# Cross attention of a decoder layer: TensorE's program laid out flat over 16 sequences, and the order of three steps changed on ScalarE, VectorE and GpSimd

## The chip, the cores and the metric

One Trainium2 chip, one core. The metric is the device time of one execution in microseconds (us); of several runs the median is given. TensorE works out all matrix products, ScalarE (ACT), VectorE (DVE) and GpSimd (POOL) prepare operands and evaluate softmax, SyncE (SP) issues the loads and stores. Each engine has a program of its own; semaphores tie them together.

## The reference, cut to what matters

Three residual blocks in float32: self-attention on 16 sequences of 56 tokens, cross attention from these tokens to a context of 1500 rows a sequence, and a mixture of low-rank experts. The change touches cross attention alone:

```python
hidden_states = jnp.concatenate([context, latents], axis=1)      # 16 x (1500 + 56) x 512
q = (latents @ Wq).reshape(b, q_len, 4, 8, 128)                  # 4 key heads, 8 query heads each
k = (hidden_states @ Wk).reshape(b, kv_len, 4, 128)
v = (hidden_states @ Wv).reshape(b, kv_len, 4, 128)
scores = jnp.einsum('bqhgd,bkhd->bhgqk', q, k) * scale
attn = jax.nn.softmax(scores, axis=-1)
out = jnp.einsum('bhgqk,bkhd->bqhgd', attn, v).reshape(b, q_len, 4096)
return out @ Wo
```

## The kernel before, in words

Four stages follow each other: self-attention (`sa`), the query projection (`qp`), cross attention (`ca`), and the output projection with the experts (`oe`). Every float32 operand of a matmul is kept as two parts, a high part (rounded, written by ScalarE) and a low part (the value less its high part, by VectorE or GpSimd), and a product is three matmuls, `mm3` (L84 to L88). That is why nearly every matmul of the profile has line L86, L87 or L88; the tiles tell them apart.

In cross attention the work goes sequence by sequence, and in a sequence by four *periods*, j = 0 to 3, one for each key head. The 1556 keys are 13 chunks (c), twelve of 128 and one of 20. The scores of a head are 448 columns wide: 8 query heads by 56 tokens. A period j of TensorE has two halves. In the first, the weighted sums of the head before (`weighted`, into `ca_out`) alternate with the scores of this head (`scores`, into `ca_bank`). In the second, new operands are projected: in even periods the values of two heads, in six banks (`values`, n = 0 to 5 for the other engines), in odd periods the keys of two heads, in eight banks (`keys`, n = 0 to 7; `ca_bank` as well). In between stand `turn_max`, which transposes the key maxima, `wide_max`, which spreads them over the partitions, and `turn_sum` for the sums of the weights. In period 3 the keys belong to the next sequence, so the next sequence's context has to be split by then.

The other engines do these things for each period, in an order written out by hand:

- ScalarE: `scores_out` (L1013) copies each chunk of scores out; `exponentials` (L1019) takes a part of four chunks (the last part one chunk); `high_weights` (L1031) rounds a pair of chunks of weights; `high_kv` (L1003 for keys, L1006 for values) rounds a projected bank; `high_ctx` (L997) rounds one of four groups of the next sequence's context, groups 0 and 1 in period 2, groups 2 and 3 in period 3.
- VectorE: `key_max` (L1110), `row_max` (L1115), `shift` (L1121, scores less their maximum), `low_kv` (L1097, L1101), `low_weights` (L1142), `row_sum` and `divide`.
- GpSimd: `sums` (L968, L971), one addition for each chunk of weights, and `low_ctx` (L959), the low part of a context group in four instructions.
- SyncE: queries, context groups and stores (L883 to L918). Two raw buffers hold four groups, so the load of group 2 waits for `low_ctx(0)` and the load of group 3 for `low_ctx(1)`. Behind the load of group 3 stand a small load of 56 tokens (L890) and the queries for the next period.

Five PSUM banks serve scores and projections in turn: `scores(j, 0)` after an even period waits for `low_kv` of n = 5, and `scores_out` waits for the sum over the same chunk one period before, since it overwrites the weights. Each engine runs its list in order, so an instruction that waits holds up all behind it.

On every engine the first and the last of the 16 sequences are written out, and a hardware loop covers the 14 between them (`sequences`, in `cross_attention`); in the loop, the values waited for are worked out from the loop's register (`need`, L97 to L105).

Of the kernel before, what the change touches and what calls it, by code (L numbers as in the profile page):

```python
# [28 lines left out]
NB, T, S_CTX = 16, 56, 1500  # L29
# [780 lines left out]
def cross_attention(nc, split, ident, ctx_dram, xn2T, q_dram, vt_dram, oT_dram, inv_dram):  # L810
# [8 lines left out]
    with ExitStack() as stack:  # L819
# [133 lines left out]
        @block.gpsimd  # L953
        def _(pool):
            def low_ctx(unit, g):
                for c in range(DC):
                    need(pool, c_hi, unit, CX, g * DC + c + 1)
                    s = group_cols(g)
                    nc.gpsimd.tensor_tensor(clo[:, c, s], craw[:, g % 2, c, 0:GW[g]], chi[:, c, s].bitcast(F32),  # L959
                                            ALU.subtract).then_inc(c_lo, 1)  # L960

            def sums(unit, j, part):
                for c in PARTS[part]:
                    w = CW[c]
                    need(pool, exp_ok, unit, NJ * NPART, j * NPART + part + 1)
                    if c == 1:
                        need(pool, st_ps, unit, NJ, j)
                        nc.gpsimd.tensor_tensor(su[:], pr[:, 0], pr[:, 1], ALU.add).then_inc(sum_ok, 1)  # L968
                    elif c > 1:
                        need(pool, sum_ok, unit, NJ * NMAX, j * NMAX + c - 1)  # L970
                        nc.gpsimd.tensor_tensor(su[0:w], su[0:w], pr[0:w, c], ALU.add).then_inc(sum_ok, 1)  # L971

            def run(unit, first, last):
                for j in range(NJ):
                    if j == NJ - 1 and not last:
                        low_ctx(unit, 3)
                    for part in range(NPART):
                        sums(unit, j, part)
                        if j == 2 and not last and part == 1:
                            low_ctx(unit, 0)  # L980
                            low_ctx(unit, 1)
                    if j == 2 and not last:
                        low_ctx(unit, 2)

            blanks(pool, 8, m.sem("pool_blanks"))
            nc.gpsimd.memset(vtail[:].bitcast(F32), 0.0).then_inc(zero_ok, 1)
            nc.gpsimd.memset(ptail[:].bitcast(F32), 0.0).then_inc(zero_ok, 1)
            sequences(pool, run)

        @block.scalar  # L990
        def _(act):
            def high_ctx(unit, g):
                per = 32 + 16 * (g % 2)
                need(act, raw_in[g % 2], unit, per, per if g >= 2 else 16)
                need(act, kv_ps, unit, KV_BATCH, KV_FROM[3] + min(group_chunks(g)[-1] // 2 + 1, NV))
                for c in range(DC):
                    nc.scalar.activation(chi[:, c, group_cols(g)], craw[:, g % 2, c, 0:GW[g]], ACT.Copy).then_inc(c_hi, 1)  # L997

            def high_kv(unit, j, n):
                need(act, kv_ps, unit, KV_BATCH, KV_FROM[j + 1] + n + 1)  # L1000
                if j % 2:
                    g, h = n // 2, n % 2
                    nc.scalar.activation(khi[:, h, group_cols(g)], bank[:, kv_bank(j, n), 0:GW[g]], ACT.Copy).then_inc(kv_hi, 1)  # L1003
                else:
                    out = vhi[:, 2 * n:2 * n + 2].rearrange("p c d -> p (c d)")
                    nc.scalar.activation(out, bank[:, kv_bank(j, n), 0:2 * WC], ACT.Copy).then_inc(kv_hi, 1)  # L1006

            def scores_out(unit, j, c):
                w = CW[c]
                need(act, s_ps, unit, CHUNKS, j * NCH + c + 1)  # L1010
                need(act, lo_ok, unit, NJ * NPAIRS, (j - 1) * NPAIRS + c // 2 + 1)
                need(act, sum_ok, unit, NJ * NMAX, (j - 1) * NMAX + max(c, 1))
                nc.scalar.activation(pr[0:w, c], bank[0:w, c % NBANK, 0:NQ], ACT.Copy).then_inc(s_out, 1)  # L1013

            def exponentials(unit, j, part):
                c0, c1 = PARTS[part][0], PARTS[part][-1] + 1
                w = CW[c0]
                need(act, sub_ok, unit, NJ * NPART, j * NPART + part + 1)
                nc.scalar.activation(pr[0:w, c0:c1], pr[0:w, c0:c1], ACT.Exp).then_inc(exp_ok, 1)  # L1019

            def high_weights(unit, j, p):
                c = 2 * p
                need(act, exp_ok, unit, NJ * NPART, j * NPART + c // PART + 1)
                if p == NPAIRS - 1:
                    need(act, pv_ok, unit, CHUNKS, j * NCH)
                    for row in range(2):
                        nc.scalar.activation(ptail[row * TAIL_ROWS:row * TAIL_ROWS + TAIL], pr[0:TAIL, c], ACT.Copy).then_inc(hi_ok, 1)
                else:
                    free = j * NCH + PAIRS[p - RING][-1] if p >= RING else (j - 1) * NCH + PAIRS[latest(NPAIRS - 1, RING, p)][-1]
                    need(act, pv_ok, unit, CHUNKS, free + 1)  # L1030
                    nc.scalar.activation(pth[:, pair_slots(p)], pr[:, c:c + 2], ACT.Copy).then_inc(hi_ok, 1)  # L1031

            def period(unit, j, before, after, last):
                ctx_next = not last
                for c in range(NCH):
                    p = c // 2 + RING
                    if before and c % 2 == 0 and p < NPAIRS:
                        high_weights(unit, j - 1, p)
                    scores_out(unit, j, c)
                    if j == NJ - 1 and ctx_next and c == NCH - 1:  # L1040
                        high_ctx(unit, 2)
                if j % 2 == 0:
                    for n in range(NV):
                        if after:
                            high_kv(unit, j, n)
                        if n == 1:
                            exponentials(unit, j, 0)
                            high_weights(unit, j, 0)
                        if n == 2:
                            exponentials(unit, j, 1)  # L1050
                            high_weights(unit, j, 1)
                        if n == 3:
                            exponentials(unit, j, 2)
                            exponentials(unit, j, 3)
                            if j == 2 and ctx_next:
                                high_ctx(unit, 0)
                        if n == 4:
                            high_weights(unit, j, 2)
                        if n == 5 and j == 2 and ctx_next:
                            high_ctx(unit, 1)  # L1060
                else:
                    for n in range(NK):
                        if after:
                            high_kv(unit, j, n)
                        if n == 1 and j == NJ - 1 and ctx_next:
                            high_ctx(unit, 3)
                        if n == 2:
                            exponentials(unit, j, 0)
                            high_weights(unit, j, 0)
                        if n == 3:  # L1070
                            exponentials(unit, j, 1)
                            high_weights(unit, j, 1)
                        if n == 4:
                            exponentials(unit, j, 2)
                            exponentials(unit, j, 3)
                        if n == 5:
                            high_weights(unit, j, 2)

            def run(unit, first, last):
                for j in range(NJ):  # L1080
                    period(unit, j, not (first and j == 0), not (last and j == NJ - 1), last)

            for n in range(NK):
                high_kv((-1, 0), NJ - 1, n)
            act.wait_ge(zero_ok, 2)
            sequences(act, run)
            for p in range(RING, NPAIRS):
                high_weights(LAST, -1, p)

        @block.vector  # L1090
        def _(dve):
# [60 lines left out]
            def period(unit, j, before, after):  # L1152
# [7 lines left out]
                if j % 2 == 0:  # L1160
# [10 lines left out]
                        divide(unit, j)  # L1171
                    low_weights(unit, j, 0)
                    low_kv(unit, j, 3)
                    low_kv(unit, j, 4)
                    low_weights(unit, j, 1)
                    low_kv(unit, j, 5)
                    low_weights(unit, j, 2)
                else:
# [37 lines left out]
        def _(pe):  # L1216
# [113 lines left out]
            for n in range(NK):  # L1330
                if n >= NBANK:
                    kv_free((-1, 0), NJ - 1, n)
                keys((-1, 0), NJ - 1, n)
            sequences(pe, run)
            for c in range(NCH):
                weighted(LAST, 0, c)
            turn_sum(LAST, 0)
# [449 lines left out]
```

## Time and profile before

| | |
|---|---|
| time, median of 3 runs | 2932.36 us (2923.56 to 2932.73) |
| the profiled execution | 2926.87 us, span 2925.1 us |
| granted TensorE clock, mean | 0.987 |
| PE busy (matmuls) | 2786.4 us, 95% of the span, 16380 matmuls |
| PEld busy (weight loads) | 2552.5 us, 87% |
| DVE busy | 2107.8 us, 72% |
| ACT busy | 1683.4 us, 58% |
| POOL busy | 1585.9 us, 54% |

The span is what the profile covers; the execution's own time is 1.8 us more. PE are the matmuls, PEld the loads of their stationary operand, which run ahead of the matmuls. The end of a matmul in the profile is modelled and overlaps the next one, so the distance between two starts says more than the busy time: 0.21 us for 448 columns in the rows below. An idle time in brackets stands with the instruction that ended it and with what released it; "issue" means that no semaphore shows there. Cross attention runs from about 368 to 2640 us of the span.

### The profile page before, as it was taken

How to read it: one execution, taken by the hardware profiler on the slowest of the kernel's cores; microseconds unless marked ns; L12 is line 12 of the kernel's file. 1: busy time of each engine (PE TensorE's matmuls, PEld its weight loads, DVE VectorE, ACT ScalarE, POOL GpSimd, SP SyncE). 2: the span in 40 equal slices, each digit the busy share in tenths (PEclk: the TensorE clock that was granted, in tenths of full speed). 3: DMA queues.
4: the chain of work that ended last, by engine and by line, in shares of the span. 5: the costliest groups of instructions: out<-in, count | busy, mean ns of one | idle time of the engine just before them, and what ended most of it. 6: DMA issues, size and time to landing. Idle time of an engine off the chain costs nothing. (4 is left out here: it accounts for less than half of the span.)

```text
span 2925.1 us, 51547 instructions
## 1 busy us (share of the span) xinstructions
PE 2786.4 (95%) x16380; PEld 2552.5 (87%) x16380; DVE 2107.8 (72%) x2611; ACT 1683.4 (58%) x2581; POOL 1585.9 (54%) x1161
## 2 busy tenths in 40 slices
PE   8989999999999999999999999999999999987999
PEld 6769888999898989898989899989899999975877
DVE  4622358888887888787878788878888888882344
ACT  2322446676666666666666666666666667662321
POOL 1222327575757575757575757575666657552230
PEclk9989999999999999999999999999999999998999
DMA  2146612222222222222122213131212212114521
GB/s 83 42 157 250 219 44 48 52 49 56 52 50 49 49 49 49 49 49 49 50 50 54 50 48 72 26 78 31 68 44 54 48 50 48 32 22 156 202 71 47
DMA packets 296558, 200.87 MB, mean 69 GB/s; under 512 B 226828, under 2 KB 266348, under 8 KB 295292
## 3 DMA queue, kind: packets, MB, share of 16 engines
q1 hardware_dynamic: 281328, 161.94, 21.4%
q10 hardware_dynamic: 14172, 32.51, 3.0%
q8 instruction: 152, 2.49, 0.4%
q0 software_dynamic: 816, 3.19, 0.3%
q14 instruction: 90, 0.74, 0.1%
HBM read 143.48 MB, written 50.97 MB: 66 GB/s over the span
## 5 line engine op out<-in xcount | busy, mean ns | idle before, releaser
L971 POOL TENSOR_TENSOR ca_keysum<-ca_keysum,ca_weights 128x448 f32<-128x448 f32 (+1 forms) x704 | 1055.6, 1499 | 60.0 <-POOL ca_keysum L971 0.4
L1013 ACT ACTIVATE ca_weights<-ca_bank 128x448 f32<-128x448 f32 (+1 forms) x832 | 449.9, 541 | 299.2 <-PE ca_bank L88 209.6
L1142 DVE TENSOR_TENSOR ca_weights_lo<-ca_weights,ca_weights_hi 128x896 fp32r<-128x896 f32 x384 | 564.6, 1481 | 31.5 <-ACT ca_weights_hi L1031 31.3
L1110 DVE TENSOR_TENSOR ca_keymax<-ca_bank,ca_keymax 128x448 f32<-128x448 f32 (+1 forms) x704 | 437.6, 622 | 132.5 <-ACT ca_weights L1013 112.3
L968 POOL TENSOR_TENSOR ca_keysum<-ca_weights 128x448 f32<-128x448 f32 x64 | 74.2, 1160 | 754.0 <-ACT ca_weights L1019 752.5
L1121 DVE TENSOR_TENSOR ca_weights<-ca_weights,ca_max_wide 128x1792 f32<-128x1792 f32 (+1 forms) x256 | 419.1, 1658 | 77.5 <-PE ca_max_wide L1290 77.5
L86 PE MATMUL ca_bank<-split_w_hi,split_ctx_hi 128*128 128x256 f32 x1536 | 440.9, 287 | 3.9 <-DVE ca_keymax L1110 1.5
L88 PE MATMUL ca_bank<-split_w_hi,split_ctx_lo 128*128 128x256 f32 x1536 | 431.3, 281 | 0.0
L87 PE MATMUL ca_bank<-split_w_lo,split_ctx_hi 128*128 128x256 f32 x1536 | 430.2, 280 | 0.0
L1031 ACT ACTIVATE ca_weights_hi<-ca_weights 128x896 fp32r<-128x896 f32 x384 | 364.3, 949 | 72.3 <-PE ca_out L88 54.5
L86 PE MATMUL ca_bank<-split_ctx_hi,split_w_hi 128*128 128x384 f32 (+1 forms) x1024 | 354.7, 346 | 9.7 <-DMA ca_ident<-ident 8.1
L1019 ACT ACTIVATE ca_weights<-ca_weights 128x1792 f32<-128x1792 f32 (+1 forms) x256 | 354.7, 1413 | 5.0 <-DVE ca_weights L1121 5.0
L88 PE MATMUL ca_bank<-split_ctx_hi,split_w_lo 128*128 128x384 f32 (+1 forms) x1024 | 348.6, 340 | 0.0
L87 PE MATMUL ca_bank<-split_ctx_lo,split_w_hi 128*128 128x384 f32 (+1 forms) x1024 | 347.8, 340 | 0.0
L86 PE MATMUL ca_bank<-ca_q_hi,ca_k_hi 128*128 128x448 f32 (+1 forms) x832 | 306.3, 368 | 21.4 <-DVE ca_v_lo L1101 18.8
L959 POOL TENSOR_TENSOR split_ctx_lo<-split_ctx_raw,split_ctx_hi 128x384 fp32r<-128x384 f32 (+1 forms) x240 | 309.7, 1324 | 18.7 <-ACT split_ctx_hi L997 18.7
L88 PE MATMUL ca_bank<-ca_q_hi,ca_k_lo 128*128 128x448 f32 (+1 forms) x832 | 305.6, 367 | 0.0
L86 PE MATMUL ca_out<-ca_weights_hi,ca_v_hi 128*128 128x448 f32 x768 | 283.4, 369 | 23.3 <-issue 13.0
L86 PEld LDWEIGHTS ca_bank<-split_w_hi,split_ctx_hi 128*128 128x128 f32 x1536 | 288.9, 188 | 18.8 <-DVE ca_keymax L1110 18.8
L87 PE MATMUL ca_bank<-ca_q_lo,ca_k_hi 128*128 128x448 f32 (+1 forms) x832 | 305.0, 367 | 0.0
L87 PEld LDWEIGHTS ca_bank<-split_w_lo,split_ctx_hi 128*128 128x128 f32 x1536 | 290.2, 189 | 0.0
L88 PEld LDWEIGHTS ca_bank<-split_w_hi,split_ctx_lo 128*128 128x128 f32 x1536 | 289.0, 188 | 0.0
(177 smaller groups left out, 5250.2 us busy)
## 6 DMA issues: line engine op xcount, KB each, us to landing
split_ctx_raw<-ctx SPq DMA_DIRECT2D x45, 768.0 KB, 4.9
q<-qp_q_stage_hi ACTq DMA_DIRECT2D x32, 448.0 KB, 2.5
q<-qp_q_stage_lo ACTq DMA_DIRECT2D x32, 448.0 KB, 2.7
ca_q_hi<-q SPq DMA_DIRECT2D x64, 224.0 KB, 3.4
ca_q_lo<-q SPq DMA_DIRECT2D x64, 224.0 KB, 3.8
ca_inv_wide<-inv SPq DMA_DIRECT2D x64, 224.0 KB, 3.6
oT<-ca_out_stage SPq DMA_DIRECT2D x64, 224.0 KB, 2.8
oe_o_raw<-oT SPq DMA_DIRECT2D x32, 448.0 KB, 3.4
```

Of the source, the lines that this page charges most:

```text
L86: nc.tensor.matmul(out, a[0], b[0], start=start, stop=False)
L87: nc.tensor.matmul(out, a[0], b[1], start=False, stop=False)
L88: return nc.tensor.matmul(out, a[1], b[0], start=False, stop=stop)
L959: nc.gpsimd.tensor_tensor(clo[:, c, s], craw[:, g % 2, c, 0:GW[g]], chi[:, c, s].bitcast(F32), ALU.subtract).then_inc(c_lo, 1)
L968: nc.gpsimd.tensor_tensor(su[:], pr[:, 0], pr[:, 1], ALU.add).then_inc(sum_ok, 1)
L971: nc.gpsimd.tensor_tensor(su[0:w], su[0:w], pr[0:w, c], ALU.add).then_inc(sum_ok, 1)
L1013: nc.scalar.activation(pr[0:w, c], bank[0:w, c % NBANK, 0:NQ], ACT.Copy).then_inc(s_out, 1)
L1019: nc.scalar.activation(pr[0:w, c0:c1], pr[0:w, c0:c1], ACT.Exp).then_inc(exp_ok, 1)
L1031: nc.scalar.activation(pth[:, pair_slots(p)], pr[:, c:c + 2], ACT.Copy).then_inc(hi_ok, 1)
L1110: nc.vector.tensor_tensor(mx[0:w], bank[0:w, c % NBANK, 0:NQ], pr[0:w, 0] if c == 1 else mx[0:w], ALU.max).then_inc(max_ok, 1)
L1121: nc.vector.tensor_tensor(pr[0:w, c0:c1], pr[0:w, c0:c1], wide[0:w, 0:NQ].unsqueeze(1).broadcast_to([w, c1 - c0, NQ]), ALU.subtract).then_ ...
L1142: nc.vector.tensor_tensor(ptl[:, s], pr[:, c:c + 2], pth[:, s].bitcast(F32), ALU.subtract).then_inc(lo_ok, 1)
```

## The change: one program without a loop, and three reorders

TensorE's program of cross attention calls `run` 16 times with constant sequence numbers, so that all waits are on constants and no branch is left in it. ScalarE, VectorE, GpSimd and SyncE keep their loops. In even periods ScalarE takes the exponentials of a part ahead of the value copy `high_kv` of the same step, not behind it; `high_weights` and `high_ctx(0)` stay behind the copy. In even periods VectorE does `low_weights(1)` ahead of `low_kv(4)`. In period 2 GpSimd does `low_ctx(1)` after the sums of all four parts, not after those of the second.

```diff
 GpSimd, run:
                         if j == 2 and not last and part == 1:
                             low_ctx(unit, 0)
-                            low_ctx(unit, 1)
                     if j == 2 and not last:
+                        low_ctx(unit, 1)
                         low_ctx(unit, 2)
 ScalarE, period, even j:
                     for n in range(NV):
-                        if after:
-                            high_kv(unit, j, n)
                         if n == 1:
                             exponentials(unit, j, 0)
-                            high_weights(unit, j, 0)
                         if n == 2:
                             exponentials(unit, j, 1)
-                            high_weights(unit, j, 1)
                         if n == 3:
                             exponentials(unit, j, 2)
                             exponentials(unit, j, 3)
-                            if j == 2 and ctx_next:
-                                high_ctx(unit, 0)
+                        high_kv(unit, j, n)
+                        if n == 1:
+                            high_weights(unit, j, 0)
+                        if n == 2:
+                            high_weights(unit, j, 1)
+                        if n == 3 and j == 2 and ctx_next:
+                            high_ctx(unit, 0)
 VectorE, period, even j:
                     low_weights(unit, j, 0)
                     low_kv(unit, j, 3)
+                    low_weights(unit, j, 1)
                     low_kv(unit, j, 4)
-                    low_weights(unit, j, 1)
                     low_kv(unit, j, 5)
                     low_weights(unit, j, 2)
 TensorE:
-            sequences(pe, run)
+            for b in range(NB):
+                run((b - 1, 1), b == 0, b == NB - 1)
```

`after` is true in every even period, so its going changes nothing.

## Rows read from the trace of the kernel before

**Rows 1.** Windows of TensorE: length, PE busy (matmuls), granted clock, DMA share, GB/s
```profile
399.00:539.00 140.00, 136.61 (x834) 1.00 0.18 45
```

**Rows 2.** Waits of the weight loads: us in total, times, longest us
```profile
PEld ca_max_wide L1285 <- issue: 23.6, 14, 1.7
PEld ca_out L86 <- issue: 17.2, 13, 1.6
```

**Rows 3.** Timeline of TensorE where a sequence begins: start us, us, instruction, idle before
```profile
521.67 0.37 PE L86 MATMUL ca_out<-ca_weights_hi,ca_v_hi 128*128 128x448 f32 x1
521.88 0.36 PE L87 MATMUL ca_out<-ca_weights_lo,ca_v_hi 128*128 128x448 f32 x1
...
804.04 0.47 PE L86 MATMUL ca_out<-ca_weights_hi,ca_v_hi 128*128 128x448 f32 x1 [1.25 <-issue]
...
943.58 0.34 PE L88 MATMUL ca_bank<-split_ctx_hi,split_w_lo 128*128 128x404 f32 x1
945.16 0.47 PE L86 MATMUL ca_out<-ca_weights_hi,ca_v_hi 128*128 128x448 f32 x1 [1.24 <-issue]
```

**Rows 4.** Timeline of TensorE, period 3 of one sequence, and period 1 of the next
```profile
909.17 0.48 PE L86 MATMUL ca_bank<-ca_q_hi,ca_k_hi 128*128 128x448 f32 x1 [1.07 <-DVE ca_v_lo L1101]
...
923.31 0.37 PE L88 MATMUL ca_bank<-ca_q_hi,ca_k_lo 128*20 128x448 f32 x1
923.81 0.44 PE L86 MATMUL ca_bank<-split_ctx_hi,split_w_hi 128*128 128x384 f32 x1
...
927.55 0.65 PE L1285 MATMUL ca_max_wide<-ca_ident,ca_keymax 128*112 128x128 f32 x4 [1.38 <-DVE ca_keymax L1110]
...
981.08 0.47 PE L86 MATMUL ca_bank<-ca_q_hi,ca_k_hi 128*128 128x448 f32 x1 [0.28 <-DVE ca_v_lo L1101]
```

**Rows 5.** Timeline of ScalarE, periods 2 and 3, and into the next sequence
```profile
895.58 0.60 ACT L1006 ACTIVATE ca_v_hi<-ca_bank 128x512 fp32r<-128x512 f32 x1 [3.08 <-PE ca_bank L88]
...
907.08 0.57 ACT L1006 ACTIVATE ca_v_hi<-ca_bank 128x512 fp32r<-128x512 f32 x1
...
921.23 0.55 ACT L1013 ACTIVATE ca_weights<-ca_bank 128x448 f32<-128x448 f32 x1 [1.98 <-POOL ca_keysum L971]
...
930.72 1.82 ACT L997 ACTIVATE split_ctx_hi<-split_ctx_raw 128x404 fp32r<-128x404 f32 x4
933.27 0.49 ACT L1003 ACTIVATE ca_k_hi<-ca_bank 128x384 fp32r<-128x384 f32 x1 [0.72 <-PE ca_bank L88]
...
943.96 0.51 ACT L1003 ACTIVATE ca_k_hi<-ca_bank 128x404 fp32r<-128x404 f32 x1 [0.80 <-PE ca_bank L88]
946.70 0.96 ACT L1031 ACTIVATE ca_weights_hi<-ca_weights 128x896 fp32r<-128x896 f32 x1 [2.23 <-PE ca_out L88]
```

**Rows 6.** Timeline of VectorE, period 2
```profile
892.29 2.02 DVE L1121 TENSOR_TENSOR ca_weights<-ca_weights,ca_max_wide 128x1792 f32<-128x1792 f32 x1 [1.12 <-PE ca_max_wide L1290]
...
906.36 0.69 DVE L1101 TENSOR_TENSOR ca_v_lo<-ca_bank,ca_v_hi 128x512 fp32r<-128x512 f32 x1 [2.92 <-ACT ca_v_hi L1006]
906.97 1.54 DVE L1142 TENSOR_TENSOR ca_weights_lo<-ca_weights,ca_weights_hi 128x896 fp32r<-128x896 f32 x1
908.44 0.68 DVE L1101 TENSOR_TENSOR ca_v_lo<-ca_bank,ca_v_hi 128x512 fp32r<-128x512 f32 x1
```

**Rows 7.** Timeline of GpSimd, periods 2 and 3
```profile
907.52 12.56 POOL L959 TENSOR_TENSOR split_ctx_lo<-split_ctx_raw,split_ctx_hi 128x384 fp32r<-128x384 f32 x8
920.04 6.08 POOL L971 TENSOR_TENSOR ca_keysum<-ca_keysum,ca_weights 128x448 f32<-128x448 f32 x5
927.18 3.95 POOL L959 TENSOR_TENSOR split_ctx_lo<-split_ctx_raw,split_ctx_hi 128x384 fp32r<-128x384 f32 x4 [1.06 <-ACT split_ctx_hi L997]
```

**Rows 8.** Timeline of SyncE's queue, period 2: issues alone
```profile
921.20 0.55 SPq L890 DMA_DIRECT2D split_ctx_raw<-xn2T  x1
```

**Rows 9.** DMA issues: count, size of one, median us from issue to landing
```profile
split_ctx_raw<-xn2T SPq DMA_DIRECT2D x15, 112.0 KB, 4.3
```

**Rows 10.** The page's DMA queues: packets, MB, share of 16 engines
```profile
q8 instruction: 152, 2.49, 0.4%
```

## The prediction

> **What bounds the kernel now.** I looked first at TensorE over one sequence of cross attention: matmuls fill 136.61 of 140.00 us at granted clock 1.00 [rows 1], so a gain has to come out of what is left between them, or out of nothing. Next, the waits of its weight-load half [rows 2], since a weight load shows an idle stretch from the end of the load before it, while a matmul's modelled end hides part of it. Two entries there stand on lines that the change touches: 13 waits of 1.32 us (17.2 / 13) before the weighted sums `ca_out`, put down to "issue", no semaphore; and 14 of 1.69 us (23.6 / 14) before the transposes of the key maxima. The timeline shows where they lie. The 13 are the loop's back edges: after the last key matmul at 943.58, the first weighted matmul starts at 945.16, 1.24 us idle, with no releaser. At 521.67, where the flat first sequence enters the loop, the same matmul has no idle before it [rows 3]. The others are fixed places in each sequence [rows 4]: 1.07 us before the scores of j=3, an extra 0.30 before its first keys (923.31 to 923.81, where 0.20 is the step), and 1.38 before its `turn_max`. Between these places TensorE runs almost without a gap, so what is taken out of one of them arrives at the end, unless a later wait takes it back. Last I followed the three other engines through j=2 and j=3 [rows 5 to 7], and SyncE's loads [rows 8, 9].
>
> **The flat layout.** It removes 13 back edges on TensorE alone; the other engines keep their loops. The weight-load idle is 1.32 us each, of which 0.02 is ordinary: 17 us. Is the fetch of a longer program a cost? The loop is fetched anew anyway: the instruction queue with 152 packets carries 2.49 MB, 16.4 KB a packet [rows 10], too much for a program held once. The flat first sequence fetches straight ahead, and 399 to 539 us has 140.0 - 136.6 = 3.4 us idle in all [rows 1]: the stalls of j=3, at the size they have later, make up 1.07 + 1.38 of it, which leaves 0.9 for everything else. So I price fetch at zero; its bound is one back edge per block (rival 4).
>
> Here a rule speaks against the change. The row shows 1.24 us idle at the back edge [rows 3]. The Trainium skill, Advanced Engine Details and Errata, section Control Flow Timing, puts a compare-and-branch at about 108 ns. By that rule an estimate for 13 edges is 1.4 us, and the sum below would lose 16 us. The trace disagrees: twelve times as much stands at the place of the branch and none where the loop is entered.
>
> Does another wait follow? ScalarE has its own back edge. Its copy of the last keys starts at 943.96, the next instruction at 946.70 after 2.23 us idle [rows 5]. If all 2.23 is its branch, `high_weights` for pair 3 ends at 947.66 as now, and VectorE's low part near 948.8. TensorE, starting at 943.77, wants it for weighted chunk 6, after eleven groups of three matmuls at 0.21 us each [rows 3], at 950.6: 1.8 us to spare.
>
> **VectorE's and ScalarE's reorders (j=2).** Scores of j=3 wait for VectorE's last `low_kv`, 908.44 to 909.12. It stands behind `low_weights(1)` (906.97, 1.54 us), which stands behind `low_kv(4)` (906.36), for which VectorE had idled 2.92 us [rows 6]. The change puts `low_weights(1)` into that idle time, so `low_kv(5)` follows ScalarE's copy directly: 907.08 + 0.57 = 907.65 [rows 5], done at 908.33 instead of 909.12. That is 0.79 us. The same chain in j=0, not behind anything, leaves 0.28 us idle at 981.08 against 1.07 [rows 4]: 0.79 again. ScalarE's part: it idles 3.08 us before the second value copy [rows 5] although VectorE's first shift is done at 892.29 + 2.02 = 894.31 [rows 6]; the exponential now starts there instead of after the copy at 896.1. The copies in between come up to 0.5 us later, hidden, because TensorE needs only the last (scores) and the first (bank reuse) of them early; the queue reaches the last copy no later. 15 sequences have this context work: 15 x 0.79 = 12 us. Bounds: nothing (if ScalarE's order makes the last copy late), 15 x 1.07 = 16.
>
> **GpSimd's reorder (j=2 to j=3).** Now eight context subtractions (907.52, 12.56 us) stand before the last five key sums, which run 920.04 to 926.12 [rows 7]. ScalarE's `scores_out` of j=3 waits for these sums (1.98 us at 921.23, then chunk by chunk [rows 5]), so the key maxima are late, and `turn_max` with them. With four subtractions moved behind, the sums begin some 6.3 us (12.56 / 2) earlier, and before ScalarE's scores reach them. Both stalls of j=3 should go: 1.69 + 0.30 - 0.1 (an ordinary wait remains in the step) = 1.9 us, x 15 = 28.5. Bounds: 0, if another wait ends `scores_out` equally late; 30.
>
> What is late next: the low part of context group 1. Sums start up to 1.7 us earlier with the exponential, but more splits of VectorE now fall into them; a subtraction costs 1.57 in that stretch and 0.99 at 927.18 [rows 7]. I take 906.8 for the start of group 0, 913.1 its end, 6.1 to 7.9 for five sums, then four at 0.99: group 1 is done at 923.2 to 925, say 924.3, against 920.1 now. Queued behind it are SyncE's load of group 3, with its token piece, and the next queries. The token piece goes out at 921.20, 1.1 us after the subtraction, [rows 8], and takes 4.3 [rows 9]: landed near 929.7. ScalarE reaches `high_ctx(3)` at 930.72 now [rows 5], and 0.8 + 1.9 = 2.5 to 2.7 us earlier after the change: 928.2. So ScalarE, in order, waits 1.5 us (0.4 to 2.2) where it waited for nothing; behind it stand the key copies and the exponentials of j=3. Its idle times of 0.72 and 0.80 at 933.27 and 943.96 [rows 5] absorb 1.5. What is left, 0 to 0.7 us, falls on the first scores of the next sequence; I take 0.2, x 14 = -3 us. TensorE's own use of group 1 (the third key bank, copied at 933.27, begun some 2.2 earlier, so 928.5 after the change) has 3 us to spare. The queries go out near 926 for a use past 942.
>
> **Sum.** 17 + 12 + 28.5 - 3 = 54.5 us. The profiled execution took 2926.9 (span 2925.1, 1.8 around it): 2872. It stands 5.5 below the median of the runs shown and within their spread, so I put 2 us on top: 2874. Its own range is 2866 to 2880. A change within 0.3%, some 9 us, can't be told from none here.
>
> **Rivals.**
> 1. *The late group bites.* At its bound, 0.7 us a sequence, 10 us instead of 3: 2881. For it: the landing is already past ScalarE's need. Against: two idle times behind it.
> 2. *The back edge stays in another form.* ScalarE's branch becomes what TensorE meets: 17 us lost, 2891. Against: 1.8 us of slack. The rule of a cheap branch gives nearly the same by rows: what stands at 945.16 is then not the branch and stays, 2891. (Its page: the Trainium skill, Advanced Engine Details and Errata, Control Flow Timing.) Against: 521.67.
> 3. *The reorders move nothing.* Other waits end at the same times; only the 17 us remain: 2912. Against: VectorE's 2.92 us of idle and the chain through 921.23 are plain to see.
> 4. *Slower.* A straight stream must bring each 16.4 KB in time; if every block stalled TensorE as a back edge does, 1.32 us, some 103 blocks (one in 19 us = 2925 / 152, over 14 sequences of 945.16 - 804.04 = 141 us [rows 3]) would cost 136: 3010. It decides from 54.5 / 103 = 0.53 us a block. Against: the flat stretch 399 to 539 has seven blocks and 0.9 us that is not accounted for.
>
> **Chances.** Forecast 0.58; rival 1 0.17; rival 2 0.06 by ScalarE and 0.04 by the rule; rival 3 0.09 with its halves; no change that can be measured 0.03; rival 4 0.03. Faster 0.94, same 0.03, slower 0.03. The range reaches from all terms at their best (17 + 16 + 30 = 63 us: 2864, less the scatter of the runs, some 4: 2860) to rival 2 and part of rival 3: 2895.
>
> **What would show it.** Right: no "issue" wait of `ca_out` weight loads at sequence starts; idle before j=3's scores near 0.28; no wait of `turn_max` in j=3; `scores_out` no longer released by `ca_keysum`; periods of a sequence near 137 us instead of 141. A wait of ScalarE on `split_ctx_raw` before `high_ctx(3)` and one of TensorE on `ca_k_lo` at the next first scores show the late group. Wrong: gaps in the middle of matmul groups without a wait, one per 16.4 KB (rival 4); a wait of scores on `ca_v_lo` still near 1.07; `turn_max` waiting on `ca_keymax` as before.

## The result, and the profile after

The changed kernel takes 2892.72 us (median of 4 runs, 2892.47 to 2895.43) beside 2931.43 for the kernel before on the same chip (2923.56 to 2932.73): ratio 0.9876, interval 0.9857 to 0.9894. That is 39 us less by the medians and 1.2% by the ratio, where 2874 and about 57 us were forecast: the sign is right, the size is not. The profiled execution took 2892.47 us, span 2890.7, against 2926.87.

Windows of TensorE first, each from the first weighted matmul of a sequence to that of the next, and one short stretch. The columns are length, PE busy, granted clock, DMA share, GB/s.

```profile
800.58:939.04 138.46, 136.40 (x834) 1.00 0.21 50
939.04:1079.75 140.71, 137.77 (x833) 0.99 0.22 52
1079.75:1216.86 137.11, 136.22 (x834) 1.00 0.23 53
942.80:946.20 3.40, 3.40 (x10) 0.50 0.00 0
```

Before, a sequence took about 141 us throughout; now the same work takes from 137.1, the length predicted, to 140.7. Something irregular has come in. The waits of the weight loads between 400 and 2560 us (total, times, longest) show where:

```profile
PEld ca_bank L86 <- issue: 43.4, 49, 2.6
PEld ca_bank L86 <- DVE ca_keymax L1111: 19.0, 32, 1.9
```

Both entries of [rows 2] are gone, the back edge and `ca_max_wide`. In their place scores (`ca_bank`) wait up to 2.6 us, in the first line. The second line is an old wait that has become smaller: it had 27.5 us in 47 times before. The timeline of TensorE shows period 3 of one sequence and the start of the next (start, duration, instruction, idle before):

```profile
906.24 0.44 PE L86 MATMUL ca_bank<-ca_q_hi,ca_k_hi 128*128 128x448 f32 x1 [0.25 <-issue]
...
922.65 0.60 PE L1286 MATMUL ca_max_wide<-ca_ident,ca_keymax 128*112 128x128 f32 x4
...
939.04 0.37 PE L86 MATMUL ca_out<-ca_weights_hi,ca_v_hi 128*128 128x448 f32 x1
...
940.05 0.36 PE L88 MATMUL ca_out<-ca_weights_hi,ca_v_lo 128*128 128x448 f32 x1
942.70 0.61 PE L86 MATMUL ca_bank<-ca_q_hi,ca_k_hi 128*128 128x448 f32 x1 [2.29 <-issue]
943.11 0.57 PE L87 MATMUL ca_bank<-ca_q_lo,ca_k_hi 128*128 128x448 f32 x1
...
946.10 0.43 PE L86 MATMUL ca_out<-ca_weights_hi,ca_v_hi 128*128 128x448 f32 x1
946.36 0.37 PE L87 MATMUL ca_out<-ca_weights_lo,ca_v_hi 128*128 128x448 f32 x1
946.57 0.36 PE L88 MATMUL ca_out<-ca_weights_hi,ca_v_lo 128*128 128x448 f32 x1
```

The old stalls are gone: 0.25 us of idle before the scores of j=3 instead of 1.07, and none before `turn_max` and none where the sequence begins [rows 3, 4]. But the first scores of the new sequence come 2.65 us after the matmul before them, 2.45 more than a step. From there to 946.10 matmuls stand 0.37 us apart instead of 0.21: the window 942.80 to 946.20 has granted clock 0.50, the level of 1.2 GHz.

Follow the wait back. VectorE, ScalarE, GpSimd and SyncE at that place:

```profile
940.06 0.56 DVE L1098 TENSOR_TENSOR ca_k_lo<-ca_bank,ca_k_hi 128x384 fp32r<-128x384 f32 x1 [1.86 <-ACT ca_k_hi L1003]
940.54 1.57 DVE L1143 TENSOR_TENSOR ca_weights_lo<-ca_weights,ca_weights_hi 128x896 fp32r<-128x896 f32 x1
942.03 1.05 DVE L1098 TENSOR_TENSOR ca_k_lo<-ca_bank,ca_k_hi 128x404 fp32r<-128x404 f32 x2
```

```profile
925.39 0.49 ACT L1003 ACTIVATE ca_k_hi<-ca_bank 128x384 fp32r<-128x384 f32 x1 [2.00 <-PE ca_bank L88]
929.64 1.83 ACT L997 ACTIVATE split_ctx_hi<-split_ctx_raw 128x404 fp32r<-128x404 f32 x4 [3.76 <-DMA split_ctx_raw<-xn2T]
931.38 0.47 ACT L1003 ACTIVATE ca_k_hi<-ca_bank 128x384 fp32r<-128x384 f32 x1
...
939.57 0.47 ACT L1003 ACTIVATE ca_k_hi<-ca_bank 128x384 fp32r<-128x384 f32 x1
```

```profile
905.07 5.69 POOL L959 TENSOR_TENSOR split_ctx_lo<-split_ctx_raw,split_ctx_hi 128x384 fp32r<-128x384 f32 x4
910.72 8.14 POOL L971 TENSOR_TENSOR ca_keysum<-ca_keysum,ca_weights 128x448 f32<-128x448 f32 x5
918.83 7.88 POOL L959 TENSOR_TENSOR split_ctx_lo<-split_ctx_raw,split_ctx_hi 128x384 fp32r<-128x384 f32 x8
...
923.90 0.55 SPq L890 DMA_DIRECT2D split_ctx_raw<-xn2T  x1
```

The first scores need the bank of keys n = 6, so they wait for its `low_kv`, the first of the two at 942.03. VectorE does it behind `low_weights(1)` (940.54) and `low_kv(5)` (940.06), for which ScalarE's copy at 939.57 was late. From 931.38 to there ScalarE runs without a gap. It is late because `high_ctx(3)` waited 3.76 us for the token piece. That was issued at 923.90, 1.1 us after `low_ctx(1)`, the first half of the x8 at 918.83, which the change put behind the sums at 910.72. This is the chain that the prediction named under "what is late next"; only its size is another. It is called the late group from here on.

### The profile page after: what moved, and what is told of

It reads as the page before. It is cut to its first block and busy times, and to the rows that moved or that the text cites. A ratio compares the mean times of both kernels' runs of the same rounds, so it can differ in the third digit from the quotient of the medians.

```text
span 2890.7 us, 50230 instructions
## 1 busy us (share of the span) xinstructions
PE 2779.6 (96%) x16380; PEld 2556.1 (88%) x16380; DVE 2113.1 (73%) x2611; ACT 1684.8 (58%) x2581; POOL 1578.9 (55%) x1161
## 5 line engine op out<-in xcount | busy, mean ns | idle before, releaser
L971 POOL TENSOR_TENSOR ca_keysum<-ca_keysum,ca_weights 128x448 f32<-128x448 f32 (+1 forms) x704 | 1093.6, 1553 | 60.0 <-POOL ca_keysum L971 0.4
L1143 DVE TENSOR_TENSOR ca_weights_lo<-ca_weights,ca_weights_hi 128x896 fp32r<-128x896 f32 x384 | 557.7, 1463 | 16.4 <-ACT ca_weights_hi L1031 15.7
L86 PE MATMUL ca_bank<-ca_q_hi,ca_k_hi 128*128 128x448 f32 (+1 forms) x832 | 307.9, 370 | 27.5 <-issue 26.9
L959 POOL TENSOR_TENSOR split_ctx_lo<-split_ctx_raw,split_ctx_hi 128x384 fp32r<-128x384 f32 (+1 forms) x240 | 266.2, 1140 | 37.2 <-ACT split_ctx_hi L997 37.2
```

Source lines behind the costliest of these rows:

```text
L86: nc.tensor.matmul(out, a[0], b[0], start=start, stop=False)
L1143: nc.vector.tensor_tensor(ptl[:, s], pr[:, c:c + 2], pth[:, s].bitcast(F32), ALU.subtract).then_inc(lo_ok, 1)
```

## The experiments

One table for all. "A sequence" is the distance between the first weighted matmuls of the 2nd and the 16th sequence, over 14. The four stalls are means over sequences 2 to 15, in us: the distance from the start of the matmul before to the start of this one, less the time of the former's columns at 2.4 GHz, worked out from each trace's timeline. Such a figure is called the excess of a matmul.

| kernel | us | ratio to before [95%] | a sequence | first weighted | first scores | scores j=3 | `turn_max` j=3 |
|---|---|---|---|---|---|---|---|
| before | 2931.43 | 1 | 140.85 | 1.09 | 0.02 | 1.25 | 1.55 |
| the change | 2892.72 | 0.9876 [0.9857, 0.9894] | 138.51 | 0.02 | 1.44 | 0.43 | 0.01 |
| flat alone | 2907.61 | 0.9938 [0.9918, 0.9958] | 139.43 | 0.02 | 0.02 | 1.29 | 1.47 |
| reorders alone | 2902.88 | 0.9926 [0.9905, 0.9948] | 139.17 | 0.84 | 1.03 | 0.38 | 0.01 |
| no GpSimd reorder | 2886.06 | 0.9860 [0.9833, 0.9886] | 137.96 | 0.02 | 0.03 | 0.43 | 1.03 |
| own buffer | 2865.19 | 0.9789 [0.9766, 0.9812] | 136.79 | 0.01 | 0.02 | 0.42 | 0.01 |
| own buffer, loop | 2884.23 | 0.9851 [0.9834, 0.9867] | 137.89 | 1.03 | 0.02 | 0.38 | 0.02 |
| own buffer, GpSimd old | 2888.75 | 0.9866 [0.9848, 0.9883] | 138.31 | 0.01 | 0.02 | 0.42 | 1.25 |
| own buffer, ScalarE old | 2873.18 | 0.9813 [0.9795, 0.9830] | 137.04 | 0.01 | 0.02 | 0.64 | 0.02 |
| own buffer, VectorE old | 2868.95 | 0.9804 [0.9786, 0.9822] | 136.78 | 0.01 | 0.02 | 0.45 | 0.02 |

The kernel before ran beside them at 2924.4 us for the next four and at 2925.7 for the last four (medians of 7).

**1. The flat program alone.** The kernel before, with one edit:

```diff
-            sequences(pe, run)
+            for b in range(NB):
+                run((b - 1, 1), b == 0, b == NB - 1)
```

> Theory (late context group): the flat layout takes out the 13 back edges and nothing follows, since without GpSimd's reorder the load of group 3 lands in time; 16.5 us faster than before, 2914 us. TensorE's waits before j=3's scores (1.07 us idle) and its turn_max (1.38) stand as before. Rival (ScalarE's own branch is met by TensorE once its own branch is gone): a new wait of about 1 us before the first scores of every sequence here too, and the time at 2925 to 2931 us.

Measured 0.9938, 17 to 18 us faster. Its window of the same kind, and no entry `ca_out` left among the waits:

```profile
951.34:1090.74 139.40, 136.46 (x833) 1.00 0.22 51
```

No wait has come in where ScalarE has its own branch (first scores 0.02), so rival 2 falls, by ScalarE as by the rule of the cheap branch. That rule (the Trainium skill, Advanced Engine Details and Errata, Control Flow Timing) would have given an estimated 1.4 us; the measurement decides against it as the price of this back edge. The fetch of a longer program (rival 4) costs nothing that shows.

**2. The reorders alone.** The changed kernel with TensorE's loop put back, the edit above reversed.

> TensorE keeps its loop; only the three reorders. Theory (late context group): TensorE comes 1.27 us later to the first scores of a sequence, because of its back edge, so of their mean wait of 1.44 us some 0.3 is left; gains of 12.6 and 28.6 us less 4: 2894 us, the same as the whole change, so that the flat layout adds nothing on top of the reorders. Rival (the parts add up): the whole change less the 16.5 us of the back edges, 2909 us, with the wait at the first scores as long as in the whole change.

Measured 0.9926, 2903: between the two, and my number missed. TensorE at the same kind of place, after `high_ctx(3)` had waited 3.76 us as well:

```profile
938.21 0.47 PE L86 MATMUL ca_out<-ca_weights_hi,ca_v_hi 128*128 128x448 f32 x1 [0.88 <-issue]
...
940.93 0.74 PE L86 MATMUL ca_bank<-ca_q_hi,ca_k_hi 128*128 128x448 f32 x1 [1.23 <-DVE ca_k_lo L1098]
```

Here the releaser of the first scores is named, `ca_k_lo`. Excess 1.05 at the back edge and 1.41 behind it make 2.46, as much as the one stall of 2.46 in the changed kernel. Back edge and late group overlap: both must be over before the first scores, and the longer one sets the time. By the traces the flat layout on top of the reorders was therefore worth some 9 us (14 x 0.66) instead of the 17 it has alone. The times alone don't show this: the two ratios differ by 0.0050, or 15 us, and their intervals leave room for 6 as well as for 23. In the mean the two stalls make 1.87 here and 1.46 in the changed kernel. What stands beside the difference is that in this run 7 of 15 token pieces landed late (5.4 to 6.0 us instead of 4.3), against 3 of 15 in the changed kernel.

**3. The change without GpSimd's reorder.**

```diff
                         if j == 2 and not last and part == 1:
                             low_ctx(unit, 0)
+                            low_ctx(unit, 1)
                     if j == 2 and not last:
-                        low_ctx(unit, 1)
                         low_ctx(unit, 2)
```

> The whole change with GpSimd's order of before. Theory (late context group): the waits at turn_max and before the first keys of j=3 come back (28.6 us), the wait at the first scores and the slow clock behind it go (some 27 us): 2894 us, the same as the whole change. Rival (the wait at the first scores comes from ScalarE's branch and its reorder, not from the load): it stays, and the time is 2921 us.

Measured 0.986, 2886 us, no worse than the whole change; 2894 was expected. ScalarE, then TensorE:

```profile
928.18 1.82 ACT L997 ACTIVATE split_ctx_hi<-split_ctx_raw 128x404 fp32r<-128x404 f32 x4
```

```profile
925.00 0.65 PE L1286 MATMUL ca_max_wide<-ca_ident,ca_keymax 128*112 128x128 f32 x4 [1.31 <-DVE ca_keymax L1111]
```

`high_ctx(3)` doesn't wait any more, in any of the 15 sequences, and the first scores don't either (one by 0.2 us). `turn_max` does again, but by 1.03 us in the mean and not by the 1.55 of before, so less came back than the 28.6 us expected. In the change as made, GpSimd's reorder only swaps one wait for another.

**4. A raw buffer of its own for group 3.** The changed kernel, with the load of group 3 freed from `low_ctx(1)`: it goes to a third buffer, early in period 2, as soon as the sequence before has used it (all earlier `low_ctx` done). To make room, the two raw buffers lose the columns that only group 3 needed, one output stage is left of two, and the spread sums share the tile of the key maxima.

```diff
...
+        craw3 = m.sb("ctx_raw_last", [P, DC, GWMAX])
+        raw3_in = m.sem("ctx_in_last")
+
+        def raw(g):
+            return craw3 if g == NG - 1 else craw[:, g % 2]
...
-        iwide = m.sb("inv_wide", [P, NQ])
-        ost = m.sb("out_stage", [P, 2, NQ])
+        iwide = mx
+        ost = m.sb("out_stage", [P, 1, NQ])
...
-                        for g in (2, 3):
-                            need(sp, c_lo, unit, CX, (g - 1) * DC)
+                        for g in (3, 2):
+                            need(sp, c_lo, unit, CX, 0 if g == 3 else DC)
...
```

> The whole change, with a raw buffer of its own for context group 3, so that its load no longer waits for the low part of group 1 (room for it from a single output stage and from the buffer of the key maxima, which takes the widened inverse). Theory (late context group): ScalarE doesn't wait before its copy of group 3, the wait at the first scores is under 0.1 us, no slow clock in the loop: 27 us faster than the whole change, 2866 us. Rival (ScalarE's branch): the wait at the first scores stays at 1 us or more, and the time within 5 us of the whole change's 2893.

Measured 2865.19, as expected. SyncE issues the token piece at 894.91 instead of behind `low_ctx(1)`; ScalarE takes group 3 without a wait, and TensorE's first scores follow at the ordinary step:

```profile
894.91 0.54 SPq L895 DMA_DIRECT2D ca_ctx_raw_last<-xn2T  x1
```

```profile
919.28 1.82 ACT L1004 ACTIVATE split_ctx_hi<-ca_ctx_raw_last 128x404 fp32r<-128x404 f32 x4
```

```profile
933.40 0.37 PE L88 MATMUL ca_out<-ca_weights_hi,ca_v_lo 128*128 128x448 f32 x1
933.61 0.37 PE L86 MATMUL ca_bank<-ca_q_hi,ca_k_hi 128*128 128x448 f32 x1
```

In the weight loads' waits (400 to 2560 us) the issue entry falls from 43.4 us in 49 waits to

```profile
PEld ca_bank L86 <- issue: 19.2, 33, 0.6
```

and the granted clock stays at 1.00 between the sequences. Every wait that the change had brought is gone, while those that it removed stay away. The edit frees the load in two ways at once, by the buffer and by its place in SyncE's order, and run 3 frees it in a third way: the late load was the cause. This is the fastest version run.

**5 to 8. One part at a time, with the load free.** Each is the own-buffer version with one part put back to the order of before.

5, TensorE's loop:

```diff
-            for b in range(NB):
-                run((b - 1, 1), b == 0, b == NB - 1)
+            sequences(pe, run)
```

> The version with a buffer of its own for group 3 (ratio to the kernel before 0.979), with TensorE's loop put back. My theory: in the run of the three reorders alone the back edge lay partly in front of a wait for the late group, so the flat layout on top of them was worth only about 10 us. With no such wait behind it the back edge costs its full price again: about 1.2 us before the first weighted matmul of each of the 13 sequences that the loop runs through, first scores of a sequence at 0.02 us throughout, 16 us in all: ratio 0.984 to 0.985. Rival (something else behind the back edge absorbs part of it, whatever the load does): 10 us or less, 0.982 or below.

Measured 0.9851, slower than the own buffer by 0.0062 or 18 us; the trace gives 14 x (137.89 - 136.79) = 15. Weight loads, 400 to 2560 us:

```profile
PEld ca_out L86 <- issue: 16.3, 13, 1.6
```

The back edge is back at its full price, so in run 2's trace it was the late group that hid part of it.

6, GpSimd's order:

```diff
                         if j == 2 and not last and part == 1:
                             low_ctx(unit, 0)
+                            low_ctx(unit, 1)
                     if j == 2 and not last:
-                        low_ctx(unit, 1)
                         low_ctx(unit, 2)
```

> The version with a buffer of its own for group 3, with GpSimd's order as before (both first context groups after two parts of the sums). My theory: GpSimd's reorder is worth nothing only as long as it delays the load; with the load free it is worth what it takes out of turn_max in period 3, which in the run without it was 1.03 us a sequence: 15 to 16 us more, ratio 0.984 to 0.985. Rival 1 (the full term of the prediction, 1.9 us a sequence, since ScalarE's reorder does not help here): 28 us, 0.988 to 0.989. Rival 2 (the reorder is worth nothing in itself): 0.979.

Measured 0.9866: 0.0077 or 22 us slower, between my 15 to 16 and rival 1's 28. `turn_max` waits 1.25 us a sequence in the mean (0.6 to 1.5):

```profile
922.31 0.65 PE L1293 MATMUL ca_max_wide<-ca_ident,ca_keymax 128*112 128x128 f32 x4 [1.28 <-DVE ca_keymax L1118]
```

GpSimd's reorder is worth 22 us where the load doesn't hang on it, and nothing where it does. The rest of the term's 28.5 stays away even with GpSimd's old order: in run 1, where ScalarE and VectorE had their old orders as well, `turn_max` waited 1.47 us and the first keys with the matmul behind them another 0.4, here 1.25 and 0.15. ScalarE's earlier exponential, with which the sums begin, is the likely reason; no run took it alone.

7, ScalarE's order:

```diff
                     for n in range(NV):
+                        if True:
+                            high_kv(unit, j, n)
                         if n == 1:
                             exponentials(unit, j, 0)
...
-                        high_kv(unit, j, n)
...
```

> The version with a buffer of its own for group 3, with ScalarE's order as before (value copy ahead of the exponential). In the trace of that version the first exponential starts at 885.84 us, 1.8 us before the second value copy frees it in the old order, and ScalarE idles 0.33 and 0.59 us before the last value copy; 0.57 us of copying comes ahead. My theory: the last value copy is then about 0.3 us late and the sums 1.8 us late, which the sums' slack hides: 15 x 0.3 = 5 us, ratio 0.980 to 0.981, at most 0.98 us of wait before the scores of period 3 and none at turn_max. Rival (late sums hold up scores_out again and turn_max with it): 15 us or more, 0.984 or above.

Measured 0.9813, 0.0024 or 7 us slower, at intervals that overlap; the trace says 14 x 0.25 = 3.5. The scores of j=3 wait 0.22 us longer and `turn_max` not at all, as expected; the rival falls.

```profile
906.89 0.44 PE L86 MATMUL ca_bank<-ca_q_hi,ca_k_hi 128*128 128x448 f32 x1 [0.46 <-issue]
```

8, VectorE's order:

```diff
+                    low_kv(unit, j, 4)
                     low_weights(unit, j, 1)
-                    low_kv(unit, j, 4)
```

> The version with a buffer of its own for group 3, with VectorE's order as before (low_weights(1) between low_kv(4) and low_kv(5)). In the trace of that version low_kv(4) starts at 896.91 us, takes 0.69, low_weights(1) 1.08, and the last value copy ends at 898.92. My theory: with ScalarE's reorder there is room for low_weights(1) at its old place too (896.91 + 0.61 + 1.0 = 898.5, before 898.95), so either reorder alone takes the 0.79 us out and VectorE's is worth nothing beside ScalarE's: ratio 0.979, wait before the scores of period 3 at 0.4 us. Rival (the prediction's: it is VectorE's order that takes the 0.79 us out): 12 us, 0.983, that wait near 1.2 us.

Measured 0.9804, not told apart from 0.9789; a sequence takes 136.78 against 136.79. VectorE at the place:

```profile
898.37 0.69 DVE L1109 TENSOR_TENSOR ca_v_lo<-ca_bank,ca_v_hi 128x512 fp32r<-128x512 f32 x1 [1.44 <-ACT ca_v_hi L1013]
898.98 1.25 DVE L1150 TENSOR_TENSOR ca_weights_lo<-ca_weights,ca_weights_hi 128x896 fp32r<-128x896 f32 x1
900.39 0.69 DVE L1109 TENSOR_TENSOR ca_v_lo<-ca_bank,ca_v_hi 128x512 fp32r<-128x512 f32 x1 [0.16 <-ACT ca_v_hi L1013]
```

`low_weights(1)` sits between the two copies again and is still done 0.16 us before the last copy lets `low_kv(5)` go. With ScalarE's new order there is room for it there.

## Why the prediction was wrong in its size, step by step

**The flat layout, 17 us: right.** In the trace the first weighted matmuls lost 15.0 us of excess in 13 places, and 1.3 on the matmul behind each. Alone it measured 17 to 18 us, with the load free 15 to 18.

**VectorE's and ScalarE's reorders, 12 us: right as a sum, wrong in who earns it.** The scores of j=3 lost 12.5 us of excess. The prediction gave this to VectorE's order; runs 7 and 8 show that either order does nearly all of it alone: without ScalarE's 3.5 us are lost, without VectorE's none that can be seen.

**GpSimd's reorder, 28.5 us: right in the changed kernel's trace.** Over the 15 sequences `turn_max` lost 23.1 us of excess and the first keys of j=3 with the matmul behind them 5.6, 28.7 in all. Only 22 of them come back with GpSimd's old order in run 6; which part of the change holds the rest is not shown.

**What is late next, 3 us: this is the step that failed.** The mechanism was right and the term mis-sized: it had 1.5 us of wait, nearly all of it absorbed by ScalarE's idle times, and 0.2 us left for TensorE. The first scores lost 21.3 us where 3 were forecast, 1.44 a sequence in the mean. Two halves:

- *The wait.* Over the 15 sequences it is 1.43 to 3.76 us, mean 2.52. ScalarE's waits, 400 to 2560 us, with one of the 15 put down to TensorE:

```profile
ACT split_ctx_hi L997 <- DMA split_ctx_raw<-xn2T: 35.3, 14, 3.8
...
ACT split_ctx_hi L997 <- PE ca_bank L88: 2.4, 1, 2.4
```

 ScalarE was where the prediction put it: it reached `high_ctx(3)` at 925.88, 19.6 us after the scores of j=3 at 906.24 (forecast 928.2 after 908.4, 19.8). `low_ctx(1)` was done 16.3 us after those scores in the mean, not 15.9; the piece took 4.67 in the mean, not 4.3, because three took 5.55 to 5.72; small things make up the rest of 1.0 us.
- *The absorption.* TensorE's stall is the wait less 1.05 us in most sequences (2.40 gives 1.34, 1.43 gives 0.39; over all 0.86 to 1.30, mean 1.08), not less 1.5. The prediction added ScalarE's two idle times, 0.72 and 0.80. The first one, before the copy of n = 2, does absorb. The second one, before the last copy, absorbs nothing, because the chain leaves ScalarE two copies earlier: from the copy of n = 5 to VectorE, and there through `low_kv(5)`, `low_weights(1)` and `low_kv(6)`. From the copy of n = 2 to the first scores this chain needs 942.70 - 931.38 = 11.3 us. Before, that copy began at 933.27 [rows 5], and without the back edge the first scores could have started 6 x 0.21 after 943.77, at 945.0: 11.7. Slack 0.4 and the 0.72 make 1.1, about the mean found.

An idle time was counted as slack without asking whether the path still ran through that engine there. The range of the wait (0.4 to 2.2) then carried 0.7 us at most into the sum: its bound, 10 us, was itself less than half of what came.

**A cost not in the sum.** Behind the three longest stalls (2.45, 2.46 and 2.47 us) the granted clock stood at 0.50 for 3.4 us each time, which costs half of it, an estimate from the matmuls' 0.37 us instead of 0.21: 3 x 1.7 = 5 us. The three stand in the three sequences with a late token piece.

**The sum.** 16 + 12.5 + 28.7 = 57 came, 21 and 5 went back: 31 by these terms. Cross attention got 33.6 us shorter from its first to its last matmul (368.2 to 2639.2 us before, 373.9 to 2611.3 now); the other 2 to 3 lie in small differences over many matmuls. The gains are what was forecast, 57.5. With the load free (run 4) they stand alone, and that kernel is 59 us faster than the one before. The mechanism of rival 1 is what happened; its price was 10 us and is 26. Rivals 2 and 4 are refuted by the trace and by run 1, rival 3 by the stalls that went away.

**What stays open.** Why the token piece lands late is a coincidence read from traces (below); no run moved the fetch alone.

## What to carry to other kernels

When a step is moved later, look for the transfer that its completion releases, and give that transfer a buffer that doesn't depend on the step before counting the gain: here the same reorder was worth 22 us with a free load and nothing without. Idle time absorbs a delay only on the path that the delay takes; follow it engine by engine to the instruction that waits last, and add only the slack that lies on it. Two stalls in front of the same instruction can overlap, as the traces of runs 2 and 5 show, so taking out one of them is worth its full price only when the other is gone.

## What the runs showed of the hardware that was not expected

**Token pieces and instruction fetches.** Loads and instruction fetches of one stretch of the changed kernel, 921 to 932 us (packets, MB, share; then count, size, us to landing):

```profile
q8 instruction: 1, 0.02, 0.6%
...
split_ctx_raw<-xn2T SPq DMA_DIRECT2D x1, 112.0 KB, 5.7
```

Over the ten traces there are 150 token pieces. Where a packet of queue q8 (16 KB, about 1 us) began within 4 us of the issue, 20 of 27 took over 5 us (5.03 to 5.97); otherwise 1 of 123 did. It is an association, not a shown cause. In the flat program the page has

```profile
q8 instruction: 122, 2.00, 0.3%
```

where the loop had 152 [rows 10]: laid out flat, the program was fetched in fewer packets, not in more. The Trainium skill (Runtime: NRT & Kernel Launch, Instruction fetch mechanics) says that straight code is fetched ahead and that a taken branch out of the fetched part stalls; runs 1 and 5 agree: 0.02 us without the branch, and 1.0 to 1.2 in the mean with it. The packets fit as well. In the three traces with the loop, at each of the 39 back edges a packet of queue q8 begins 2.6 to 3.3 us before the first weighted matmul and ends 1.6 to 1.9 us before it, whether the excess is 0.5 or 1.5 us. Where a sequence begins without a back edge, a packet began within 3.5 us of it in 2 places of 111, with no stall. That the fetch is what the back edge waits for is not shown by a run of its own.

**The clock.** After 2.29 us of idle at 942.70 TensorE's granted clock was 0.50, the level of 1.2 GHz, for 3.4 us, as behind the two other stalls of that size; stalls of up to 1.85 us in the same trace show none. In run 2 the two pauses shown (0.88 and 1.23 us, with 1.4 us of matmuls between) were followed by such a stretch too, and so was one other pair (excess 0.82 and 1.66), while a stall of 2.04 and a pair of 0.96 and 1.52 there were not. So the length of a pause alone doesn't say here whether the clock falls.
